# Gates of a mixture-of-experts layer worked out for two row tiles at once, in a fused graph layer

**Trace summary.** How to read it: one execution, slowest core, us unless ns; L and a number is a source line. 1 busy time by engine, 2 the same in 40 slices (tenths; PEclk the granted TensorE clock), 3 DMA queues, 4 the chain that set the end, 5 groups by cost and what they waited for, 6 DMA issues and landing times.

```text
span 2968.1 us, 52522 instructions
## 1 busy us (share of the span) xinstructions
PE 2623.7 (88%) x16414; PEld 1556.3 (52%) x16414; DVE 2010.3 (68%) x4750; ACT 1463.7 (49%) x2927; POOL 413.3 (14%) x536
## 2 busy tenths in 40 slices
PE   5799999999999999986379888888888888889897
PEld 4455555655555655552135555555555555555554
DVE  6585555555555555553148888888888888888887
ACT  1466666666666666652134444444444444444442
POOL 2000000000000000006531111111111111111110
PEclk9799999999999999998689999999999999999999
DMA  4365555555555555547666555555555555555553
GB/s 133 104 206 165 170 170 170 177 173 167 169 168 171 177 174 166 169 146 152 124 135 142 142 142 142 142 142 142 142 142 142 142 142 142 142 142 142 142 144 86
DMA packets 621397, 447.29 MB, mean 151 GB/s; under 512 B 520666, under 2 KB 520666, under 8 KB 621140
## 3 DMA queue, kind: packets, MB, share of 16 engines
q1 hardware_dynamic: 612088, 424.07, 52.1%
q0 software_dynamic: 8640, 20.98, 3.8%
q10 hardware_dynamic: 540, 0.98, 0.1%
HBM read 146.38 MB, written 175.31 MB: 108 GB/s over the span
## 4 chain that ended last, share of the span: by engine, by line
issue 42%; DVE 18%; DMA 17%; POOL 8%; SPq 7%; PE 4%; ACT 3%; DVEq 0%; POOLq 0%; ACTq 0%
DMA xreg<-in_x_dram 12%; POOL pa L600 6%; SPq L443 4%; DMA x_mixed_rows<-pa,e_idx 4%; DVE xreg L1160 3%; DVE xs L1139 3%; SPq L448 2%; DVE stats L1119 2%; DVE hb L1152 2%; POOL mv L603 1%; DVE phq L1134 1%; ACT pa L744 1%; DMA pa<-xs 1%; PE ps L841 1%; PE ps L842 1%
## 5 line engine op out<-in xcount | busy, mean ns | idle before, releaser
L841 PE MATMUL ps<-w_hi,pa 128*128 128x512 f16 x2528 | 960.3, 380 | 9.8 <-DMA pa<-xs 9.8
L842 PE MATMUL ps<-w_lo,pa 128*128 128x512 f16 x2528 | 960.1, 380 | 0.0
L843 PE MATMUL ps<-w_hi,pa 128*128 128x512 f16 x2528 | 959.7, 380 | 0.0
L744 ACT ACTIVATE pa<-pa,z 128x64 f32<-128x64 f32 x1264 | 310.7, 334 | 416.1 <-DVE z L1367 416.1
L1119 DVE BATCH_NORM_STATS2 stats<-xreg 128x6 f32<-128x512 f32 x158 | 101.6, 685 | 468.4 <-DMA xreg<-in_x_dram 468.3
L843 PEld LDWEIGHTS ps<-w_hi,pa 128*128 128x128 f16 x2528 | 247.9, 98 | 299.6 <-issue 2.5
L841 PEld LDWEIGHTS ps<-w_hi,pa 128*128 128x128 f16 x2528 | 247.7, 98 | 273.2 <-DMA pa<-xs 10.3
L842 PEld LDWEIGHTS ps<-w_lo,pa 128*128 128x128 f16 x2528 | 247.8, 98 | 264.4 <-issue 2.0
L725 ACT ACTIVATE m<-r,mv 128x1024 f32<-128x1024 f32 x79 | 98.0, 1241 | 448.2 <-POOL mv L605 448.2
L667 ACT ACTIVATE pa<-ps,sc 128x512 f32<-128x512 f32 x158 | 107.1, 678 | 395.7 <-PE ps L843 395.7
L841 PE MATMUL ps<-w_hi,hwT_hi 128*128 128x512 f32 x316 | 147.8, 468 | 163.2 <-DVE hwT_lo L1370 120.3
(11 more groups left out here) (240 smaller groups left out, 5012.7 us busy)
## 6 DMA issues: line engine op xcount, KB each, us to landing
xreg<-in_x_dram SPq DMA_DIRECT2D x78, 512.0 KB, 5.0
phi_q_rows<-phq SPq DMA_DIRECT2D x78, 512.0 KB, 3.6
h_rows<-hb SPq DMA_DIRECT2D x78, 512.0 KB, 2.6
x_mixed_rows<-xreg SPq DMA_DIRECT2D x156, 256.0 KB, 2.3
pa<-phi_q_rows SPq DMA_DIRECT2D x78, 512.0 KB, 3.6
xreg<-x_mixed_rows SPq DMA_DIRECT2D x156, 256.0 KB, 4.0
out_dram<-r SPq DMA_DIRECT2D x78, 512.0 KB, 3.0
r<-in_L_gnn_W_dram SPq DMA_DIRECT2D x1, 4096.0 KB, 14.6
```

The source lines that it names most:

```text
L744: o_ = act.activation(head, head, ACT.Copy, scale=z16[:, k:k + 1])
L841: pe.matmul(o, l_hi, r_hi, start=start, stop=False)
L842: pe.matmul(o, l_hi, r_lo, start=False, stop=False)
L843: return pe.matmul(o, l_lo, r_hi, start=False, stop=stop)
```

**Timings so far.**

| what | value |
|---|---|
| time, median of 3 runs | 2961.84 us (2961.56 to 2962.69) |
| profiled execution, its own time | 2969.85 us |
| its span, busy time of the engines | 2968.1 us; PE 2623.7, DVE 2010.3, ACT 1463.7, POOL 413.3 |
| stretch 1700 to 2900 us, busy | PE 1064.80, DVE 1019.59, ACT 511.69, POOL 200.41 |
| granted TensorE clock, 100 to 1300 us / 1700 to 2900 us | 0.99 / 0.96 of full speed |
| starts of the tile normalisation (L725) between 1700 and 2900 us | 65, from 1713.5 to 2893.6 us |
| issue to landing of the DMA transpose of the normalised tile | median 4.9 us |

**Computes.**

```python
xn = layernorm(x)
x = x + gnn(xn, edges, W, b) + mix(xn, Wq, Wk, Wv, Wo)     # mix: phi(q) @ kv / z, then @ Wo
# feed-forward part on flat = layernorm(x)
shared  = swiglu(flat @ w_in.T) @ w_out.T                   # hidden 32
g_probs = softmax(flat @ wg.T + gb)                         # 2 groups
g_idx   = argmax(g_probs)
masked  = where(g_idx == group_of_expert, flat @ we.T + eb, -inf)   # 8 experts, 4 a group
p_expert = softmax(masked) * g_probs[g_idx]
topv, topi = top_k(p_expert, 2);  w_se = scatter(topv at topi)
h       = swiglu(flat @ w1.T)                               # hidden 32
routed  = sum over e of (h * w_se[:, e]) @ w2[e].T
x = x + shared + routed
```

**Change tried.** The gate is worked out once for two tiles, g and g+1, in instructions that span both: the first part (`gate_in`, the exponentials, `gate_mid`) in an odd step with g = t-3, the second (`gate_out`) in the following even step with g = t-4. Bank 0 holds the final projections of two tiles side by side. The exponentials of the silu parts read that bank directly, and two copies of the shared part go to ScalarE. The feed-forward product and the output now belong to tile t-5, so six tiles of x are kept and the loop body holds six steps. In VectorE's step the z chain stands ahead of the low half of the normalised tile. `wcat1` is loaded in another order of rows, so that the gate columns are contiguous.

```diff
-    R2 = 4
+    R2 = 6
...
-        exb = sb("exb", [P, 1 + NSIL + NEXP])
+        exb = sb("exb", [P, 2, NSIL + 1 + NEXP])
...
-        GATE_EXP, GATE_READ, GATE_N = 9, 13, 27
+        GATE_EXP, GATE_HS, GATE_N = 8, 12, 23
...
 # scalar engine
-                now, post, last = t.within(NT), (t - 1).within(NT), (t - 3).within(NT)
-                p, o, r, m = t - 1, t - 2, t - 3, t + 2
+                post, last = (t - 1).within(NT), (t - 5).within(NT)
+                p, o, r, m = t - 1, t - 2, t - 5, t + 2
...
-                if o.within(NT):
-                    act.wait_ge(gate_chain, count_of(o, GATE_N, GATE_EXP))
-                    act.activation(exb[:, :], exb[:, :], ACT.Exp).then_inc(gate_exp, 1)
+                g = t - 3
+                if t.base % 2 == 1 and g.within(NT):
+                    act.wait_ge(gate_chain, pair_count(g, GATE_N, GATE_EXP))
+                    act.activation(exb[:, :, 0:NSIL],
+                                   bank(0)[:, 0:2 * FIN].rearrange("p (e n) -> p e n", e=2)[:, :, 0:NSIL], ACT.Exp,
+                                   scale=f_ninv).then_inc(gate_exp, 1)
+                    act.activation(exb[:, :, NSIL:], exb[:, :, NSIL:], ACT.Exp).then_inc(gate_exp, 1)
                 if last:
                     act.wait_ge(h_turned, count_of(r, 1, 1))
-                    wait(act, ffn_done, count_of(t - 4, 2, 2))
+                    wait(act, ffn_done, count_of(t - 6, 2, 2))
...
+                g = t - 4
+                if t.base % 2 == 0 and g.within(NT):
+                    act.wait_ge(gate_chain, pair_count(g, GATE_N, GATE_HS))
+                    wait(act, h_turned, count_of(g - 1, 1, 1))
+                    for e in range(2):
+                        act.activation(sh3[:, e, :].rearrange("p (k h) -> p k h", k=3)[:, 0:3:2, :],
+                                       hs[:, e, None, 0:HID].to_broadcast([P, 2, HID]), ACT.Copy).then_inc(sh_hi, 1)
...
 # tensor engine
-                p, o, r = t - 1, t - 2, t - 3
+                p, r = t - 1, t - 5
+                e = r.base % 2
                 now, post, last = t.within(NT), p.within(NT), r.within(NT)
                 if now:
                     mix(t, 0)
                 if last:
-                    pe.wait_ge(gate_chain, count_of(r, GATE_N, GATE_N))
+                    pe.wait_ge(gate_chain, pair_count(r, GATE_N, GATE_N))
+                    pe.wait_ge(sh_hi, pair_count(r, 2, 2))
+                    pe.wait_ge(sh_lo, pair_count(r, 1, 1))
                     for g in range(NGRP):
                         pe.transpose(ps[:, 1, g * P:(g + 1) * P],
-                                     hw[:, g * EPG:(g + 1) * EPG, :].rearrange("p e h -> p (e h)"), ident[:, :])
-                    pe.matmul(ps[0:3 * HID, 1, 2 * P:3 * P], sh3[:, :].bitcast(F32), ident[:, :],
+                                     hw[:, e, g * EPG:(g + 1) * EPG, :].rearrange("p e h -> p (e h)"), ident[:, :])
+                    pe.matmul(ps[0:3 * HID, 1, 2 * P:3 * P], sh3[:, e, :].bitcast(F32), ident[:, :],
                               start=True, stop=True).then_inc(h_turned, 1)
                 if now:
                     mix(t, 1)
...
                     pe.wait_ge(h_lo, count_of(r, 1, 1))
                     for h in range(2):
                         cols = slice(h * HALF, (h + 1) * HALF)
-                        wait(pe, out_ready, count_of(t - 4, 2, h + 1))
+                        wait(pe, out_ready, count_of(t - 6, 2, h + 1))
                         for g in range(NGRP):
                             thrice(bank(6 + h), hwT_hi[:, g, :], hwT_lo[:, g, :], w2_hi[:, g, cols],
                                    w2_lo[:, g, cols], g == 0, False)
...
                           .then_inc(ffn_done, 1)
                 if post:
                     pe.wait_ge(n_turned, count_of(p, 16, 16))
-                    if o.within(NT):
-                        pe.wait_ge(gate_chain, count_of(o, GATE_N, GATE_READ))
+                    f = bank(0)[:, p.base % 2 * FIN:(p.base % 2 + 1) * FIN]
+                    if p.base % 2 == 0 and (p.i is not None or p.base >= 2):
+                        pe.wait_ge(gate_chain, pair_count(p - 2, GATE_N, GATE_HS))
                     for c in range(C):
-                        mm = thrice(bank(0)[:, 0:FIN], nT[:, 0, c, :], nT[:, 1, c, :], fin_hi[:, c, :],
+                        mm = thrice(f, nT[:, 0, c, :], nT[:, 1, c, :], fin_hi[:, c, :],
                                     fin_lo[:, c, :], c == 0, c == C - 1)
...
 # vector engine
+            def gate_in(g):
+
+                do, at = chain(gate_chain, pair_count(g, GATE_N, 0))
+                f = bank(0)[:, 0:2 * FIN].rearrange("p (e n) -> p e n", e=2)
+                dve.wait_ge(fin_done, count_of(g, 1, 2 if (g + 1).within(NT) else 1))
+                do(dve.scalar_tensor_tensor(lg[:, :, :], f[:, :, 4 * HID:], f_inv,
+                                            gbias[:, None, :].to_broadcast([P, 2, NGRP + NEXP]), ALU.mult, ALU.add))
+                do(dve.tensor_tensor(gs[:, 0, :], lg[:, :, 1], lg[:, :, 0], ALU.subtract))
+                do(dve.tensor_scalar(gs[:, 1, :], gs[:, 0, :], 0.0, None, ALU.is_gt))
+                do(dve.scalar_tensor_tensor(exb[:, :, NSIL], gs[:, 0, :], -1.0, gs[:, 0, :], ALU.mult, ALU.min))
+                do(dve.tensor_tensor(v8[:, :, :], other_grp[:, None, :].to_broadcast([P, 2, NEXP]),
+                                     gs[:, 1, :, None].to_broadcast([P, 2, NEXP]), ALU.is_equal))
+                do(dve.scalar_tensor_tensor(v8[:, :, :], v8[:, :, :], -BIG, lg[:, :, NGRP:], ALU.mult, ALU.add))
+                do(dve.tensor_reduce(gs[:, 2, :], v8[:, :, :], AX_X, ALU.max))
+                do(dve.tensor_tensor(exb[:, :, 1 + NSIL:], v8[:, :, :],
+                                     gs[:, 2, :, None].to_broadcast([P, 2, NEXP]), ALU.subtract))
+
+            def gate_mid(g):
+
+                do, at = chain(gate_chain, pair_count(g, GATE_N, GATE_EXP))
+                dve.wait_ge(gate_exp, pair_count(g, 2, 2))
+                do(dve.tensor_scalar(rec[:, :, :], exb[:, :, 0:1 + NSIL], BIG, 1.0, ALU.min, ALU.add))
+                do(dve.reciprocal(rec[:, :, :], rec[:, :, :]))
+                f = bank(0)[:, 0:2 * FIN].rearrange("p (e n) -> p e n", e=2)
+                do(dve.scalar_tensor_tensor(hs[:, :, :], f[:, :, 0:NSIL], f_inv, rec[:, :, 0:NSIL], ALU.mult, ALU.mult))
+                do(dve.scalar_tensor_tensor(hs[:, :, :], f[:, :, NSIL:2 * NSIL], f_inv, hs[:, :, :], ALU.mult,
+                                            ALU.mult))
+
+            def gate_out(g):
+
+                do, at = chain(gate_chain, pair_count(g, GATE_N, GATE_HS))
+                pe8 = exb[:, :, 1 + NSIL:]
+                other = pe8[:, :, None, :].to_broadcast([P, 2, NEXP, NEXP])
+                mine = pe8[:, :, :, None].to_broadcast([P, 2, NEXP, NEXP])
+                do(dve.tensor_tensor(gt[:, :, :, :], other, mine, ALU.is_gt))
+                do(dve.tensor_tensor(eq[:, :, :, :], other, mine, ALU.is_equal))
+                do(dve.tensor_tensor(eq[:, :, :, :], eq[:, :, :, :],
+                                     tri[:, None, :, :].to_broadcast([P, 2, NEXP, NEXP]), ALU.mult))
+                do(dve.tensor_tensor(gt[:, :, :, :], gt[:, :, :, :], eq[:, :, :, :], ALU.add))
+                do(dve.tensor_reduce(rank[:, :, :], gt[:, :, :, :], AX_X, ALU.add))
+                do(dve.scalar_tensor_tensor(rank[:, :, :], rank[:, :, :], 2.0, pe8, ALU.is_lt, ALU.mult))
+                do(dve.tensor_reduce(gs[:, 3, :], pe8, AX_X, ALU.add))
+                do(dve.reciprocal(gs[:, 4, :], gs[:, 3, :]))
+                do(dve.tensor_tensor(gs[:, 5, :], gs[:, 4, :], rec[:, :, NSIL], ALU.mult))
+                do(dve.tensor_tensor(rank[:, :, :], rank[:, :, :],
+                                     gs[:, 5, :, None].to_broadcast([P, 2, NEXP]), ALU.mult))
+                wait(dve, h_turned, count_of(g - 1, 1, 1))
+                do(dve.tensor_tensor(hw[:, :, :, :], hs[:, :, None, HID:].to_broadcast([P, 2, NEXP, HID]),
+                                     rank[:, :, :, None].to_broadcast([P, 2, NEXP, HID]), ALU.mult))
 
             def step2(t):
-                p, o, r, m = t - 1, t - 2, t - 3, t + 2
-                now, post, gate, last, ahead = [q.within(NT) for q in (t, p, o, r, m)]
+                p, o, r, m = t - 1, t - 2, t - 5, t + 2
+                now, post, last, ahead = [q.within(NT) for q in (t, p, r, m)]
+                odd = t.base % 2 == 1
+                g = t - 3 if odd else t - 4
+                gate = g.within(NT)
                 if post:
                     mixed(p, 1).then_inc(ln2_chain, 1)
                     dve.wait_ge(ln2_chain, count_of(p, 4, 1))
...
                     dve.tensor_scalar(mv2[:, 1:2], mv2[:, 1:2], LN_EPS, LN_SCALE ** -2, ALU.add, ALU.mult)\
                        .then_inc(ln2_chain, 1)
                     dve.tensor_scalar(mv2[:, 0:1], mv2[:, 0:1], -1.0, None, ALU.mult).then_inc(ln2_chain, 1)
```

(64 more changed lines are left out.)

**Outcome.** Faster: a run takes 7.1% less time than it did.

The kernel after takes 2751.21 us (2747.51 to 2753.67, four runs) against 2961.7 us before: a ratio of 0.9288, 95% interval 0.9272 to 0.9304, or 210 us less. That lies inside the forecast range of 2735 to 2845 us and 19 us under the forecast of 2770 us.

The account below looks back on a forecast made before the run. VectorE's round was taken to bound the second pass, falling to about 14 us so that TensorE bounds it. From the time before, 2.7 us on some 76 tiles (205 us) less about 10 us given back: 2770 us, range 2735 to 2845.

Parts of the forecast that it names:

- VectorE sets the pace before: Second pass, 18.44 us a tile: VectorE, busy 1019.6 of 1200 us with short gaps taking most of the rest, sets the round.
- 3.2 us less gate work a tile: VectorE's gate: about 7 us for one tile becomes 7.7 us for two in common, about 3.2 us less a tile.
- The z move covers 1.3 us: VectorE's step: the z chain (2.7 us), put ahead of the wait for ScalarE, covers that wait's 1.3 us a tile.
- TensorE at 15.6 to 15.8 us a tile: Second pass after the change: TensorE sets the pace, its matmuls, transposes and issue gaps summing to 15.6 to 15.8 us.
- The saving of 2.7 us a tile: Second pass: each of some 76 tiles takes 2.7 us less, 205 us in all.
- Gate of a pair at 7.7 us: VectorE's gate for two tiles in common takes 7.7 us, since small instructions cost mostly their fixed part.
- The deeper pipeline gives back about 10 us: End of the kernel: the pipeline, two steps deeper, loses about 10 us of the saving.
- The slower outcome that was feared from it: Deeper order makes TensorE wait each step for transposed tile or pair's gate, 3 us a tile: 2985 us; slower had 0.04.
- The transpose for the final product comes in time: Second pass: the transpose for the final product lands 4.9 us after its issue, still in time.

**Why the prediction was right, and which step of it was wrong.**

**The main cause.** Before the change, a tile of the second pass took 18.44 us because VectorE and ScalarE wait for each other in a circle: VectorE's statistics, the normalisation by way of GpSimd and ScalarE (3.36 us until VectorE goes on), 5.33 us of VectorE up to the end of the z chain (sum, scaling and reciprocal of the z factors), the scaling by heads on ScalarE (5.24 us until VectorE goes on), and 4.5 us of VectorE up to the next statistics. Moving the z chain ahead of the wait for the normalised tile breaks it: ScalarE scales while VectorE does the low half, the mixing sum and the gate. Put back in the kernel after, it takes the whole gain away (2964.8 us). With the circle broken VectorE's own work sets the round, and the pairing of the gates takes enough out of it that TensorE, at 15.55 us a tile and busy 945.6 of 950 us, is what remains.

**Neither half gives the gain alone.** With only the z chain moved the kernel took 2892.8 us (ratio 0.978). With everything but that move it took 2964.8 us (1.003). With both it takes 2751.2 us (0.929). With the move and ten gate instructions left out in place of the pairing it took 2738.4 us (0.925), so less VectorE work is enough for the second half of the gain, at the old depth. The deeper pipeline alone took 2963.9 us (1.0025), a loss. The move with the deeper pipeline, and the move with the pairing at the old depth, were not run; that the pairing itself works only through the VectorE work that it saves is inferred from the 2738.4 us.

**VectorE sets the pace before: half right, and the wrong step.** The prediction took VectorE's 85% busy time and the small gaps for a full engine, and concluded that 3.2 us less gate work a tile would shorten the round by 3.2 us, with 1.3 us more from the move. The first part of that is false. Leaving 2.3 us of gate work out of the kernel before shortened the round by only 0.24 us (2944.1 us); the wait for the scaled tile grew from 2.5 to 132.8 us in 950 us. The gate stood in the shadow of ScalarE. The list of waits of the kernel before (1700 to 2900 us) showed 84.9 us for one hand-over and 3.3 us for the other, and a wait that is exactly filled looks like none. The idle time before ScalarE's scaling, 310.2 us on VectorE's z chain, was the sign that ScalarE in its turn was being kept waiting:

```profile
ACT pa L744 <- DVE z L1367: 310.2, 65, 5.6
...
DVE xs L1377 <- ACT xs L748: 3.3, 21, 0.2
```

Two engines that each wait for the other in turn form a circle, and its legs have to be added up, not one engine's busy time.

**The z move covers 1.3 us: too small a view of it.** Alone it did end that wait, but it gained only 0.73 us a tile, since the round then was VectorE's work, and that work had grown by about 0.4 us a tile. Taken out of the kernel after, it costs the whole 210 us.

**TensorE at 15.6 to 15.8 us a tile: right.** The sum from the distances of the matmul starts gave the end of the gain, and 15.55 us was measured. That is why the time came out right although the way to it was not: after both edits the round is limited by TensorE whichever way VectorE gets below it. In that the forecast had luck: by its own reckoning the pairing alone, 3.2 us off 18.44, would have brought VectorE below TensorE's round too, and without the z move the kernel took 2964.8 us. The saving of 2.7 us a tile that it named was 2.89 us.

**Gate of a pair at 7.7 us: right for the work, too low in place.** Undisturbed, the three parts and the low half of the shared part take 1.65, 1.99, 3.41 and 0.22 us, together 7.3 us. On average another 2.9 us a pair were lost beside GpSimd's product (below); with TensorE busy 945.6 of 950 us, VectorE had that time to spare.

**The deeper pipeline gives back about 10 us: right in size.** The deeper pipeline alone cost 7.6 us. The slower outcome that was feared from it, TensorE waiting anew in each step, did not come: TensorE's waits for VectorE add up to 4.4 us in 950.

**The transpose for the final product comes in time: right.** It still lands a median 4.8 us after its issue, and TensorE has no wait for it over the stretch.

**What to carry to other kernels.**

When two engines hand work to each other more than once in a step, write down one round of the circle with its legs before costing any work in it; work that fits beside a leg of the other engine is free, and taking it out gains next to nothing (here 12 us for 2.3 us a tile). Start the other engine's long leg as early in the step as its inputs allow, then the remaining work counts, and then it pays to shorten it. A change in two parts needs both single runs: here the parts alone were worth 2.2% and -0.3%, and together 7.1%.

**What the runs showed of the hardware.**

**A small VectorE instruction can last until a GpSimd instruction that it overlaps has ended.** The scaling of the 16 z factors took 1.23 us on average in the kernel before and 0.234 us after. In the kernel before it starts while GpSimd multiplies a 128x1024 tile, and ends with it (2405.81 and 2405.84 us; so in all 52 steps between 1700 and 2650 us, within 0.06 us):

```profile
2403.47 2.34 POOL L600 TENSOR_TENSOR pa<-pa,ksb 128x1024 f32<-128x1024 f32 x1 [5.13 <-DMA pa<-phi_q_rows]
...
2404.57 1.27 DVE L1365 TENSOR_SCALAR z<-z,sc 128x16 f32<-128x16 f32 x1
```

In the kernel after the same GpSimd instruction meets others, the first of the gate's middle and of its last part, and in some steps the low half of the normalised tile (by form, VectorE, 1700 to 2650 us; columns: count, then busy us and mean ns, idle before):

```profile
L1344 DVE TENSOR_TENSOR srcb<-exb 128x128 f32<-128x128 f32 x31 | 53.3, 1721 | 0.0
L1331 DVE TENSOR_SCALAR rec<-exb 128x130 f32<-128x130 f32 x30 | 50.6, 1688 | 0.0
...
L1387 DVE TENSOR_SCALAR z<-z,sc 128x16 f32<-128x16 f32 x61 | 14.3, 234 | 2.1
```

With the z chain put back these two gate instructions take 280 and 217 ns, and the z scaling is long again (1147 ns). So the stall did not go away with the change, it moved: 1.0 us a tile before, (1721 - 280 + 1688 - 217) / 2000 = 1.5 us a tile after. The VectorE reduction of 128x1024 beside it took its usual 1.20 us under the same GpSimd instruction. The order of the starts decides who waits. In the kernel after, the first instruction of the gate's middle part (L1331) started at least 0.07 us behind GpSimd's product 23 times, and each time it ended 0.08 to 0.10 us after it; the seven times that it started earlier or within 0.01 us of it, it took its own 0.22 us. The five times that the low half of the normalised tile was already running when the product started, it was the product that grew, from 2.35 us to between 2.7 and 3.4 us. The Trainium skill, SBUF — State Buffer, section "SBUF: two separate sides", says that VectorE and GpSimd share one pair of ports as an exclusive lock for the whole instruction, that a VectorE operation wants it in a two-port mode or with two inputs from the buffer, and that whichever starts first gets it while the other blocks fully. The trace agrees: the end times go together, the order of the starts decides, and the reduction with its one input is left alone. In which mode the small instructions ran no run shows, and none took GpSimd's product away.

**TensorE paid for its idle time with its clock as well.** In the kernel before, after 2.4 us of idleness, the first feed-forward matmuls start 0.31 and 0.27 us apart; from 2407.1 to 2410.0 us the granted clock is 0.50 and they start 0.42 to 0.43 us apart, and they come to 0.24 us only at the end of the group:

```profile
2407.52 0.63 PE L841 MATMUL ps<-w_hi,hwT_hi 128*128 128x512 f32 x1
2407.94 0.63 PE L842 MATMUL ps<-w_lo,hwT_hi 128*128 128x512 f32 x1
...
2410.46 0.40 PE L841 MATMUL ps<-w_hi,hwT_hi 128*128 128x512 f32 x1
```

0.42 us is near twice the 0.23 us at full clock, and 0.50 is the level of 1.2 instead of 2.4 GHz. The granted clock over the stretch was 0.96 before and 1.00 after. The Trainium skill, TensorE: Matmul & The Clock Gate, section "Part 1: The HAM clock gate", says that low activity halves the clock; the trace agrees. It did not set the time here: VectorE, which adds up this product, shows no wait for it in the kernel before.

**VectorE has a gap where the loop body starts again.** Once per body, before its first sum of a step (L1282 before, L1305 after), VectorE stands idle for a time that the profile puts down to no other engine ("issue"). In the kernel before, with a body of four steps, it is 9.8 us in 13 times; with the deeper pipeline alone, a body of six steps, 7.2 us in 9 times, or 0.8 us each in both. In the kernel after, also with six steps, it is 21.4 us in 9 times, up to 2.6 us. So the length of the body does not make it longer; what does is not shown. The sum also waits for TensorE's mixing product, and TensorE sets the pace there, so part of it may be such a wait. VectorE had the time to spare.
